# A two-layer graph attention kernel: another order of the engines, and extra TensorE products in five of twelve slots

### What does this kernel compute?

```python
for l in range(2):
    hh = h @ W[l];  rh = r_h @ Wr[l];  hs = hh[src];  a = Att[l]
    e = hs @ a[:d] + (hh @ a[d:2*d])[dst] + rh @ a[2*d:]
    e = where(e > 0, e, 0.01 * e)
    alpha = segment_softmax(e, dst)
    agg = segment_sum(alpha[:, None] * (hs + rh), dst)
    h = relu(agg + hh @ Loop[l])
out = layernorm(x + h)
```

### What was edited?

The slots of the dense work are dealt anew: one-hot rows of the dense group in slots 5 and 6 (before: 7), picks in 6 and 7 (before: both in 6), its fused products in 7 and 8 (before: all in 8), its chain in 9 (before: 8), its weighing in 10 and 11 of the same turn (before: 1 to 3 of the next), its adding in slot 1 (before: 4), and building and summing in three places of a slot instead of two. Within a slot, TensorE turns the window after tile 3 and scores it right after `back_to_columns` (before: both at the end of the slot), and ScalarE copies it between tiles of the weighing; the exponentials come ahead of the last cells. The first four slots of a layer do the row products after the last tile. In slots 9, 10, 11, 0 and 1 `keep_warm` sends six 128x128 products, into a part of a PSUM bank that nobody reads, ahead of the row products of the next group. Cut to its core:

```diff
+LATE_ROWS = RING
+
+
+LIGHT = (9, 10, 11, 0, 1)
+WARM = 6
...
-        ps_aside = ps_vec[:].rearrange("p (k d) -> p k d", k=4)[:, 0:4:3, :]
+        ps_aside = ps_low[:, 0:2 * P].rearrange("p (h d) -> p h d", h=2)
...
-        TURN_AT, FEATURES_AT, ROWS_AT, COLUMNS_AT, TURNED_AT = 3, 6, 8, 10, 5
+        WINDOW_TURN_AT, TURN_AT, FEATURES_AT, ROWS_AT, COLUMNS_AT = 3, 6, 8, 8, 10
...
-        DROP_AT, ALPHA_AT, ADD_AT, WINDOW_AT, PICKS_AT, HOTS_AT, SCORE_AT = 0, 1, 4, 5, 6, 7, 8
-        WEIGH_AT = {1: (0, 5), 2: (5, 10), 3: (10, K)}
+        DROP_AT, ALPHA_AT, ADD_AT, WINDOW_AT, CHAIN_AT = 0, 1, 1, 5, 9
+        WEIGH_AT = {10: (0, 7), 11: (7, K)}
         Z_PARTS = ((0, 7), (7, K))
-        BUILDS = {1: {"rows": (0,), "turned": (1, 2)}, 2: {"rows": (3,), "turned": (4, 5)},
-                  3: {"rows": (6,), "turned": (7, 8)}, 4: {"rows": (9,), "turned": (10,)},
-                  5: {"rows": (11,), "turned": (12,)}}
-        SUMMED = {6: {"rows": (0, 6), "turned": (6, 16)}, 7: {"rows": (16, 22), "turned": (22, 32)},
-                  8: {"rows": (32, 38), "turned": (38, BLOCKS)}}
+        LOW_HOTS_AT, Z_AT = 5, (6, 7)
+        HOTS_AT = {5: (0, 7), 6: (7, K)}
+        PARTS_D_AT = {7: (0, 7), 8: (7, K)}
+        RUNS_D_AT, DST_D_AT = 8, 6
+        BUILDS = {1: {"turned": (0,)}, 2: {"start": (1,), "rows": (2,), "turned": (3,)},
+                  3: {"start": (4,), "rows": (5,), "turned": (6,)}, 4: {"start": (7,), "rows": (8,), "turned": (9,)},
+                  5: {"start": (10,), "rows": (11,), "turned": (12,)}}
+        SUMMED = {6: {"start": (0, 5), "rows": (5, 10), "turned": (10, 16)},
+                  7: {"start": (16, 21), "rows": (21, 26), "turned": (26, 32)},
+                  8: {"start": (32, 37), "rows": (37, 42), "turned": (42, BLOCKS)}}
...
+                            if scoring(kind):
+                                if step == LOW_HOTS_AT:
+                                    low_hots(of_ours)
+                                if step in HOTS_AT:
+                                    dense_hots(ours, of_ours, HOTS_AT[step])
+                                if step in Z_AT:
+                                    picks(ours, of_ours, Z_AT.index(step))
+                                if step in PARTS_D_AT:
+                                    dense_parts(l, ours, of_ours, n + 1, PARTS_D_AT[step])
+                                if step == RUNS_D_AT:
+                                    dense_runs(ours, of_ours)
+                                if step == CHAIN_AT:
+                                    dense_peaks(ours, of_ours)
...
+                def keep_warm(slot, products):
+                    for _ in range(products):
+                        T.matmul(ps_sum[slot % 2][:, 3 * P:4 * P], identity[:], ones[:],
+                                 start=False, stop=False)
...
+                            def carry_peaks():
+                                lay_rows(l, after_round, after, n + 1, False)
+
+                            def window_scores():
+                                if has_window:
+                                    if step - 1 in PARTS_D_AT and scoring(kind):
+                                        pe.wait_ge(part_d_made, K * (of_ours - 1) + PARTS_D_AT[step - 1][1])
+                                    score_window(l, window_slot, n + 2)
+                                if step == DST_D_AT and scoring(kind):
+                                    score_dense_window(l, of_ours)
+
+                            add_edges(slot, n, range(0, WINDOW_TURN_AT))
                             if step == DROP_AT and building(kind):
                                 if kind != "second":
                                     dense_out_used(l, of_built - 1)
@@ -1838,50 +1868,53 @@
                                          start=True, stop=True).then_inc(last_peak_ready, 1)
                             if step == RESULT_AT and building(kind):
                                 dense_features(l, of_built)
-                            if has_before:
+                            if has_window:
                                 if step == WINDOW_AT + 1 and scoring(kind):
                                     pe.wait_ge(window_t_d_made, of_ours)
-                                turn_means(n - 1, n if last and step == SLOTS - 1 else n + 1)
+                                turn_window(l, window_round, window_slot, n + 2, not (first and step < 2))
+                            add_edges(slot, n, range(WINDOW_TURN_AT, TURN_AT))
+                            if has_before:
+                                if not has_window:
+                                    out_used(l, n - 2)
+                                turn_means(n - 1, n + 2 if has_window else (l + 1) * GS)
+                            fill("start")
                             add_edges(slot, n, range(TURN_AT, FEATURES_AT))
                             if has_before:
                                 next_features(l, before, n - 1)
-
-                            rows_at = K - 1 if last and step == SLOTS - 2 else ROWS_AT
-                            add_edges(slot, n, range(FEATURES_AT, rows_at))
                             if step == ALPHA_AT and building(kind):
                                 turn_alpha(of_built)
-                            if step == PICKS_AT and scoring(kind):
-                                pick_scores(l, of_ours, 0)
+                            if step in Z_AT and scoring(kind):
+                                pick_scores(l, of_ours, Z_AT.index(step))
                             fill("rows")
-                            if has_after:
-                                lay_rows(l, after_round, after, n + 1, False)
+
+                            rows_last = first and step < LATE_ROWS or last and step == SLOTS - 2
+                            between = has_after and not rows_last
+                            if between:
+                                if step in LIGHT:
+                                    keep_warm(slot, WARM)
+                                carry_peaks()
+                                if step == CHAIN_AT and scoring(kind):
+                                    lay_dense_rows(of_ours)
+                                add_edges(slot, n, range(ROWS_AT, COLUMNS_AT))
+                                back_to_columns(after, n + 1)
+                                window_scores()
                             if step == PARTS_AT and building(kind):
                                 turn_parts(of_built)
                             if step == MEANS_AT and building(kind):
                                 turn_dense_means(of_built)
-                            if step == HOTS_AT and scoring(kind):
-                                score_dense_window(l, of_ours)
-                            if step == SCORE_AT and scoring(kind):
-                                lay_dense_rows(of_ours)
-                            columns_early = has_after and rows_at < COLUMNS_AT
-                            if columns_early:
-                                add_edges(slot, n, range(rows_at, COLUMNS_AT))
-                                back_to_columns(after, n + 1)
-                            ins = add_edges(slot, n, range(COLUMNS_AT if columns_early else rows_at, K), not has_before)
+                            ins = add_edges(slot, n, range(COLUMNS_AT if between else ROWS_AT, K), not has_before)
                             if has_before:
                                 ins = add_carried(slot, n)
                             ins.then_inc(summed_up, 1)
-                            if has_after and not columns_early:
+                            if has_after and rows_last:
+                                carry_peaks()
                                 back_to_columns(after, n + 1)
+                                window_scores()
+                            if step == CHAIN_AT and scoring(kind):
+                                dense_back_to_columns(of_ours)
                             if step == ADD_AT and building(kind):
...
-                            if has_window:
-                                turn_window(l, window_round, window_slot, n + 2, has_before)
...
                                 pe.wait_ge(window_t_made, n + 2)
+                                if has_before:
...
-                            weigh(slot, n, range(EARLY, TURNED_AT))
+                            weigh(slot, n, range(EARLY, TURN_AT))
+                            if not (last and step >= SLOTS - 2):
+                                window_copy((slot + 2) % RING, n + 2)
+                            if has_before:
+                                keep_sums(l, n - 1, 1 - slot % 2, first and step == 1)
                             if step == MEANS_AT and building(kind):
                                 dense_averages(of_built)
+                            weigh(slot, n, range(TURN_AT, FEATURES_AT))
                             if has_before:
```

(66 more changed lines are left out.)

14 lines of the change are left out of this document (5 added, 9 removed).

### Where does the old version spend its time?

The page is one execution under the profiler, slowest core; times in us unless marked ns, Lnnn a source line. Parts: engine busy times, 40 slices in busy tenths (PEclk is TensorE's granted clock), DMA queues, the critical chain, the costliest instruction groups (busy, mean ns, idle before and its releaser), DMA issues. The chain is left out here.

```text
span 2130.8 us, 37450 instructions
## 1 busy us (share of the span) xinstructions
PE 1762.5 (83%) x8563; PEld 1307.2 (61%) x8563; DVE 1477.9 (69%) x7931; ACT 831.5 (39%) x2861; POOL 1507.8 (71%) x1582
## 2 busy tenths in 40 slices
PE   1777879998997899889847778898789878987897
PEld 1445556765676577567635545676567656755675
DVE  6777667756776676677536676777677767766774
ACT  0232335334524452454313333543353335433543
POOL 7567677777776776777457777777777677767771
PEclk9788789979999898999868877899899989988998
DMA  7375454545545544554355454545545454544540
GB/s 193 87 142 127 105 141 109 125 107 129 120 112 122 128 109 118 112 126 112 90 141 129 112 129 113 132 117 126 132 128 130 103 133 113 132 105 115 127 117 24
DMA packets 352100, 254.28 MB, mean 119 GB/s; under 512 B 51839, under 2 KB 325753, under 8 KB 351865
## 3 DMA queue, kind: packets, MB, share of 16 engines
q1 hardware_dynamic: 301945, 148.64, 26.9%
q0 software_dynamic: 49920, 103.08, 22.4%
HBM read 239.78 MB, written 11.80 MB: 118 GB/s over the span
## 5 line engine op out<-in xcount | busy, mean ns | idle before, releaser
L611 POOL DMA_INDIRECT planes<-hidden,src_idx x780 | 750.2, 962 | 293.4 <-issue 233.9
L1665 PE MATMUL ps_sum<-planes 128*128 128x260 f32 x3120 | 945.0, 439 | 15.2 <-ACT planes L1988 9.3
L611 POOL DMA_INDIRECT planes<-features,src_idx x676 | 651.4, 964 | 231.1 <-issue 200.8
L1665 PEld LDWEIGHTS ps_sum<-planes 128*128 128x128 f32 x3120 | 602.6, 212 | 167.1 <-ACT planes L1988 57.1
L1105 DVE CUSTOM_DVE_ANT_0 product<-planes,ps_vec 128x256 f32<-128x256 f32 x1560 | 550.6, 417 | 89.0 <-PE ps_vec L1614 83.6
L1988 ACT ACTIVATE planes<-planes,alpha 128x128 f32<-128x128 f32 x1560 | 492.7, 392 | 3.9
L1065 DVE TENSOR_SCALAR planes<-column,rel 128x128 f32<-128x128 f32 x1560 | 320.9, 296 | 1.2
L1952 ACT ACTIVATE window_t<-ps_turns 128x128 f32<-128x128 f32 x120 | 32.8, 273 | 631.2 <-PE ps_turns L1606 619.2
L1641 PE MATMUL ps_chain<-shift_down,run_fwd 128*1 128x128 f32 x240 | 52.8, 307 | 195.9 <-DVE run_bwd L1130 195.4
L2030 ACT ACTIVATE cells<-spare 128x300 f32<-128x300 f32 x104 | 43.8, 421 | 274.1 <-PE spare L1735 273.2
L1149 DVE SCALAR_TENSOR_TENSOR peak_b<-head_pen,ps_chain,peak_a 128x13 f32<-128x13 bf16 (+1 forms) x120 | 28.8, 240 | 164.2 <-PE ps_chain L1648 164.2
(11 more groups left out here) (307 smaller groups left out, 2298.3 us busy)
## 6 DMA issues: line engine op xcount, KB each, us to landing
planes<-edge_attr SPq DMA_DIRECT2D x120, 832.0 KB
planes<-hidden,src_idx POOLq DMA_INDIRECT x780
planes<-features,src_idx POOLq DMA_INDIRECT x676
src_row<-row_table SPq DMA_DIRECT2D x8, 832.0 KB
hot_edges<-edge_attr SPq DMA_DIRECT2D x8, 832.0 KB, 8.3
hidden<-result SPq DMA_DIRECT2D x60, 64.5 KB
window<-x SPq DMA_DIRECT2D x60, 64.0 KB
window<-hidden SPq DMA_DIRECT2D x60, 64.0 KB
```

The lines of the kernel that those rows point to most:

```text
L611: nc.gpsimd.indirect_dma_start(planes[:, X_OF[slot], t, 0:width], None, what[0:N, :], bass.IndirectOffsetOnAxis(ap=src_idx[:, slot, t:t + ...
L1665: ins = T.matmul(ps_sum[b][:, 0:S_COLS], planes[:, HOT_OF[slot], t, 0:D], added_of(slot, t), start=t == 0, stop=alone and t == K - 1)
```

### How long did it take before?

| what | before |
|---|---|
| median of 3 runs | 2154.09 us (2147.28 to 2172.83) |
| profiled execution, its own time | 2132.63 us |
| its span | 2130.8 us |
| TensorE busy (matmul) | 1762.5 us, 83% |
| TensorE weight loads busy | 1307.2 us, 61% |
| VectorE busy | 1477.9 us, 69% |
| ScalarE busy | 831.5 us, 39% |
| GpSimd busy | 1507.8 us, 71% |
| mean granted TensorE clock | 0.89 |
| VectorE idle ahead of the fused product (L1105), on TensorE's window scores (L1614) | 83.6 us |
| ScalarE idle ahead of the window copy (L1952) | 631.2 us |

### Faster or slower?

The edit saved 3.7% of the run time.

| what | before | after |
|---|---|---|
| median | 2150.69 us (4 runs, 2145.58 to 2172.83) | 2075.53 us (4 runs, 2069.43 to 2078.17) |
| ratio | | 0.9627, 95% interval 0.9556 to 0.9699 |
| span of the profiled execution | 2130.8 us | 2074.2 us |
| TensorE / VectorE / ScalarE busy | 1762.5 / 1477.9 / 831.5 us | 1766.6 / 1479.4 / 858.6 us |
| mean granted TensorE clock | 0.890 | 0.892 |

The account below looks back on a forecast made before the run. The prediction took GpSimd's gathers and issue time, 1977 us, as the floor. From 2154 us it subtracted about 54 of the 66.3 us of index waits, giving 2100 us, between 2070 and 2142.

Parts of the forecast that it names:

- GpSimd sets the pace: Whole kernel: gathers busy 1507.8 us plus 469.4 us of issue time, 1977 us of a 2131 us span, untouched by the change.
- Those waits come from one slot: Slot 8, VectorE busy 17.0 of 18 us: causes GpSimd's 66.3 us of index waits; spreading its dense work removes most.
- Earlier window scores as a margin: Window scoring within each slot: takes away VectorE's 83.6 us of waiting, giving the loop a margin over the gathers.
- The six products: Extra TensorE products in 42 slots: 55 us, nearly all inside waits summing to 195.4 us; little counted for the clock.
- The sum: Whole kernel: 2154 us less most of the 66.3 us of GpSimd's index waits, say 54, gives 2100 us.
- The strongest way to the other side: Every slot: TensorE waits for ScalarE's window copy, products on its path, stalls stay; about 2270 us; over 2% slower: 0.06.

### Why was the prediction right in direction and size, and wrong on the pace and on slot 8?

Main cause of the outcome: in the kernel before, the loop between TensorE, ScalarE and VectorE set the pace, not GpSimd's gathers. The change shortened that loop by far more than is seen, until the gathers set the pace, and the time stopped there. With one gather of 13 left out the kernel before still took 2150.6 us (2164.3 us with all 13 in the same set of runs, ratio 0.9937), the new kernel 1980.8 us against 2075.5. With 12 gathers the two kernels lie some 170 us apart, with 13 only 75 us. VectorE's waiting for gathered rows says the same: 24.1 us in the trace before, 91.0 us after.

- *The forecast.* 2100 us, between 2070 and 2142, from 2154. Measured 2075.5 us, ratio 0.9627 (0.9556 to 0.9699): inside the range, 75 us saved where I had forecast 54.
- *"GpSimd sets the pace" of the kernel before.* This step failed. The 1977 us of GpSimd's busy time and the time between gathers are near the span, but that does not make them the pace. Over 120 groups they are also 16.5 us a slot; 16.3 us is 13 gathers at 1.25. GpSimd stood idle for 66.3 us more, as the indices of a buffer are loaded only once TensorE has freed it. With 12 gathers in a group one turn of 12 slots took 205.4 us instead of 205.2, and GpSimd's index waits rose to 178.2 us. For the new kernel the sentence holds: with one gather fewer it took 95 us less, of the 140 us that 112 gathers at 1.25 us are worth.
- *"Those waits come from one slot", slot 8.* Wrong in two ways. 43.4 of the 66.3 us stood behind a slot 8, in five of its eight turns; nearly all the rest was elsewhere in the first turn of layer 0. And with the scoring of the dense group put back, slot 8 again took 25.7 us (24.8 before), yet only in the first turn a stall followed it, of 11.3 us, and the kernel took 2080.9 us. What mattered in the later turns was the slack ahead of slot 8. In the kernel before slots 2 and 3 took 17.1 us, over the 16.3 us of 13 gathers. In the new one slots 3 and 4 take 14.2 and 14.0 us; with one gather of 13 left out of both kernels, slots 0 to 5 together took 102.3 us in the old one and 87.1 us in the new one. So the other engines get ahead of the gathers, and a slot of 25 us is absorbed. Slots 8 to 10 together did not become shorter to speak of (56.8 and 55.5 us in these two kernels). The stalls themselves were also longer than the buffer's freeing asked for: in one wait of 10.0 us the buffer was free after 1.1 us, and SyncE loaded the indices 5.7 us after that.
- *Earlier window scores as a margin.* I gave VectorE's 83.6 us of waiting for them one sentence and no time. It fell to 7.1 us, and in the slots of 17.1 us it was in the loop: ScalarE copied the window after the last cells and five weighings, TensorE waited 1.74 us for the copy and VectorE 2.17 us for the scores. It was not needed for the gain, though: with the window turned, copied and scored at the end of the slot again, the new kernel took 2079.8 us.
- *The six products.* I counted 55 us of TensorE time, nearly all inside waits, and little for the clock. That held: TensorE's busy time is 44.5 us longer with them than without. Without them the new kernel took 2076.1 us at a mean granted clock of 0.872 instead of 0.892; added alone to the kernel before they made a ratio of 0.9967 (0.9936 to 0.9998). In the trace of the kernel before TensorE waited for 4.4 us in slot 8, and from 629 to 634 us, just behind that wait, the granted clock was 0.50 (1.2 GHz), and four tile instructions took 2.10 us; from 646 us it was 1.00 (2.4 GHz) again, and four such took 1.04 us. This agrees with the Trainium skill, "TensorE: Matmul & The Clock Gate", Part 1 (The HAM clock gate), by which the throttled clock is the default and activity releases it. Here the higher mean clock bought no time in the new kernel, where GpSimd set the pace.
- *The sum.* Its only term was the stalls, about 54 of 66.3 us. They fell by 63.7 us in the traces, but the idle time put down to "issue" rose by 27.0 us, of which 22.8 us are two waits in the first turn; GpSimd's two kinds of idling together give 36.7 us. So the term was put too high, and that the total still came out inside the range was in part luck: what was not priced made up for it and more. The rest of the 56.6 us between the traces was not in the sum: the tail after the last gather (41.9 to 27.5 us) and the wait at the turn of the layer (37.0 to 31.0 us) got shorter, because the loop now lags less.
- *The strongest way to the other side*, TensorE waiting for ScalarE's window copy in every slot and the products on the path, about 2270 us, did not happen.

What part of the change is needed isn't settled. Five kernels that each put a part back (the 13 products in slot 8; the window at the end; the whole scoring; scoring and window; all of the dealing) took 2078.3 to 2082.7 us: the floor of the gathers hides what each is worth. Shown is that the new order within the slots, with the six products, is enough without any of the new dealing (2080.1 us), and that the new dealing of building and weighing, with the few changes of order that all these kernels keep, is enough with the window late and the scoring piled up (2078.3 us). That both work by closing the same gap, the one before ScalarE's late copy, is read from the traces and not shown by a run; the kernel before with only the weighing moved was not tried, nor was any partial kernel with 12 gathers.

### What carries over to other kernels?

When the sums of two engines' work both come near the span, cut a little from one and time it: one gather of 13 told in a single comparison what the busy times could not. If the engine whose sum is nearest waits for buffers, suspect that the loop that frees them is the pace, and let the cut decide. And when every partial undo of a good change costs almost nothing, suspect a floor that all of them reach, and look beneath it before any part is called useless.

### What did the runs show of the hardware?

A gather of 128 rows held GpSimd for 0.94 us with 0.30 us to the next, so 1.25 us each when nothing was waited for; over a whole layer of the new kernel it was 1.27 (hidden) and 1.28 us (features). Its row ends before the data land: the last gather of a group of layer 1 ended at 1106.67 us, and VectorE, which waited for that group's rows, went on at 1108.25 us, 1.6 us later. That a GpSimd DMA's row in a profile ends when its descriptors are written and not when the data have moved is also what the Trainium skill says ("Perfetto Trace Analysis", the section on the DMA instruction of GpSimd, SWDGE).

The median of the kernel before in the sets of runs of this case was 2150.7 to 2164.3 us, with single runs from 2142.7 to 2182.8, while the new kernel's four runs stayed within 9 us. I had not expected the spread to shrink with the time. What makes it is open.
